# Row scores of two heads in two PSUM banks with one reducing read, the causal mask on TensorE, and first stores on two queues

**Trace summary.** One profiled execution on the slowest core, in us unless ns is written; L12 is line 12 of the kernel. 1 busy time (PEld: TensorE's weight loads), 2 busy tenths in 40 slices (PEclk: granted clock), 3 DMA queues, 4 the chain that ended last, 5 costly groups with the idle time before them and its releaser, 6 DMA issues.

```text
span 1578.6 us, 28016 instructions
## 1 busy us (share of the span) xinstructions
PE 1393.6 (88%) x10140; PEld 523.9 (33%) x10140; DVE 1216.7 (77%) x2972; ACT 1007.6 (64%) x1444; POOL 374.5 (24%) x791
## 2 busy tenths in 40 slices
PE   2578988998999999989999979999999999999495
PEld 1123333333322222322333433433333332344363
DVE  2578888788899999877977858999899998722232
ACT  2127776765778887765787545677877776775131
POOL 5241004402410000321330420133321041021514
PEclk9569999998999999998999988999999998999598
DMA  3633222131131111130131211021201110000000
GB/s 92 166 102 111 44 47 46 40 95 42 26 105 26 26 27 42 32 99 18 23 101 31 48 24 26 7 47 24 92 18 32 38 26 11 6 3 18 15 1 14
DMA packets 61081, 70.68 MB, mean 45 GB/s; under 512 B 18768, under 2 KB 33040, under 8 KB 60944
## 3 DMA queue, kind: packets, MB, share of 16 engines
q1 hardware_dynamic: 60944, 68.90, 17.5%
HBM read 35.97 MB, written 32.77 MB: 44 GB/s over the span
## 4 chain that ended last, share of the span: by engine, by line
PE 64%; DVE 16%; POOL 7%; ACT 5%; issue 4%; DMA 2%; SPq 2%; POOLq 0%; ACTq 0%; DVEq 0%
PE PS L533 20%; PE PS L493 12%; DVE mx L686 10%; PE PS L509 9%; PE PS L618 8%; PE PS L629 8%; ACT PR L868 3%; PE PS L552 2%; DVE bnst L697 2%; PE PS L471 2%; DMA L<-o_st 1%; SPq L1123 1%; DVE masked L683 1%; POOL rstd L983 1%; PE PS L516 1%
## 5 line engine op out<-in xcount | busy, mean ns | idle before, releaser
L686 DVE TENSOR_REDUCE mx<-PS 128x1 f32<-128x512 f32 x1280 | 804.7, 682 | 85.1 <-PE PS L493 82.2
L868 ACT ACTIVATE PR<-PS 128x1024 f32<-128x1024 f32 (+3 forms) x645 | 589.4, 927 | 257.6 <-PE PS L509 158.4
L533 PE MATMUL PS<-PR,vsb 128*32 128x512 f32 (+3 forms) x3584 | 447.4, 572 | 0.0
L493 PE MATMUL PS<-K,Q 48*128 48x512 bf16 (+3 forms) x1792 | 405.1, 376 | 47.9 <-DMA K<-k_st 23.2
L509 PE MATMUL PS<-Q,K 51*128 51x512 bf16 (+3 forms) x1792 | 319.0, 367 | 39.4 <-ACT PR L868 13.9
L493 PEld LDWEIGHTS PS<-K,Q 48*128 48x128 bf16 x1792 | 118.3, 94 | 462.9 <-DVE mx L686 155.7
L683 DVE CUSTOM_DVE_ANT_0 masked<-PS,causal 128x384 bf16<-128x384 f32 (+3 forms) x512 | 224.9, 486 | 59.9 <-PE PS L493 58.2
L870 ACT ACTIVATE PR<-PS 128x512 f32<-128x512 f32 (+3 forms) x251 | 141.6, 564 | 89.2 <-PE PS L509 71.2
L964 POOL CAST mparts<-nm 128x32 bf16<-128x32 f32 x32 | 6.8, 211 | 653.9 <-DVE nm L690 653.8
L813 DVE SCALAR_TENSOR_TENSOR acc<-PS,wt,acc 128x128 f32<-128x128 f32 x256 | 77.8, 345 | 108.1 <-PE PS L629 104.4
L509 PEld LDWEIGHTS PS<-Q,K 51*128 51x128 bf16 x1792 | 89.9, 95 | 213.0 <-DVE mx L686 62.0
(11 more groups left out here) (112 smaller groups left out, 949.6 us busy)
## 6 DMA issues: line engine op xcount, KB each, us to landing
q_st<-part SPq DMA_DIRECT2D x48, 256.0 KB, 3.4
k_st<-part SPq DMA_DIRECT2D x48, 256.0 KB, 4.0
Q<-q_st SPq DMA_DIRECT2D x64, 192.0 KB, 3.6
K<-k_st SPq DMA_DIRECT2D x64, 192.0 KB, 4.6
o_st<-OS SPq DMA_DIRECT2D x256, 18.0 KB
oT<-o_st SPq DMA_DIRECT2D x8, 512.0 KB, 4.6
X<-in_L_attn_x_dram SPq DMA_DIRECT2D x4, 512.0 KB, 5.2
out_dram<-acc SPq DMA_DIRECT2D x8, 256.0 KB, 2.3
```

What stands on the lines that cost most here:

```text
L493: nc.tensor.matmul(bank[:, 0:width], q[rows, g, qt * P:(qt + 1) * P], k[rows, g, half * CH:half * CH + width], start=True, stop=True).then ...
L533: ins = nc.tensor.matmul(PS[32 * h:32 * h + 32, AC, o:CH], vsb[j % VRING][:, kt, 9 * head:9 * head + 32], PR[t % PRING][:, h, o:CH], start ...
L686: V.tensor_reduce(top, bank[:, 0:width], AX.X, ALU.max, negate=True).then_inc(vector_taken, 1)
L868: A.activation(to[:, 2 * g:2 * g + 2, o:CH], PS[:, lo:hi + 1, o:CH], ACT.Exp).then_inc(scalar_taken, 1)
```

**Old kernel.**

| what | value |
|---|---|
| median of 3 runs | 1580.45 us (1575.44 to 1588.29) |
| profiled execution | 1580.87 us, span 1578.6 us |
| TensorE matmul busy | 1393.6 us (88%), 10140 instructions |
| VectorE busy | 1216.7 us (77%), 2972 instructions |
| ScalarE busy | 1007.6 us (64%) |
| chain that ended last | PE 64%, DVE 16%, POOL 7%, ACT 5%, issue 4% |
| 400 to 700 us | PE 277.77, DVE 279.45, ACT 230.10 us busy |
| 700 to 1000 us | PE 278.38, DVE 238.09, ACT 195.29 us busy |
| 1000 to 1300 us | PE 294.38, DVE 275.71, ACT 225.20 us busy |

**Reference program.**

```python
attn_logits = jnp.einsum('bghnd,bmhd->bghnm', q / HEAD_DIM ** 0.5, k)
attn_logits = jnp.where(causal[None, None, None, :, :], attn_logits, NEG_INF)   # first layer only
attn = jax.nn.softmax(attn_logits, axis=-1)
out = jnp.einsum('bghnm,bmhd->bghnd', attn, v)
...
scores = jnp.einsum('bqhd,bkhd->bhqk', q, k) * scale                            # second layer
probs = jax.nn.softmax(scores, axis=-1)
out = jnp.einsum('bhqk,bkhd->bqhd', probs, v).reshape(B, T, d)
```

**Change tried.** Row scores of two heads become one piece of two banks, with one semaphore increment. On diagonal blocks TensorE adds the mask with four more matmuls. VectorE reads both banks with one `tensor_reduce` that has two results if the banks are neighbours, and with two otherwise. The planner may give a row piece two banks that are not neighbours where that starts it over 0.1 us sooner. The clearing of the K buffers on VectorE moves from ahead of all steps to behind the first one. Of the first batch's parts, those of K are stored from ScalarE's queue, those of Q stay on SyncE's.

```diff
+APART = {"T": 0.2, "row": 0.1}
 ...
-        if piece[0] == "T":
+        if piece[0] in APART:
 ...
-            if at[1] + APART < at[0]:
+            if at[1] + APART[piece[0]] < at[0]:
                 first = any_two
-                reading += APART
+                reading += APART[piece[0]]
 ...
-        for r_ in range(0, 2):
-            width_ = ROWSOF[ORDER[u_][0]][4 * s_ + r_][2] / CH
-            banks.product(("row", u_, 4 * s_ + r_), "vector", 1, 0.11 * width_, 0.1 + 0.53 * width_)
+        width_ = ROWSOF[ORDER[u_][0]][2 * s_ + 0][2] / CH
+        banks.product(("row", u_, 2 * s_ + 0), "vector", 2, 0.25 * width_, 0.1 + 1.06 * width_)
 ...
-            def row_pair(t, first):
+            def row_pair(t, k):
 ...
+                diagonal = a == 0 and qt // 4 == half
                 q, k = QB[u % QRING], KB[u % QRING]
+                of = new_banks(("row", u, r))
                 for hp in range(2):
                     rows = slice(64 * hp, 64 * hp + ROWS)
-                    bank = new_narrow(("row", u, r + hp))
-                    nc.tensor.matmul(bank[:, 0:width], q[rows, g, qt * P:(qt + 1) * P],
-                                     k[rows, g, half * CH:half * CH + width],
-                                     start=True, stop=True).then_inc(vector_ready, 1)
+                    ins = nc.tensor.matmul(PS[:, of[hp], 0:width], q[rows, g, qt * P:(qt + 1) * P],
+                                           k[rows, g, half * CH:half * CH + width],
+                                           start=True, stop=not diagonal)
+                if diagonal:
+                    for part in (lower, upper):
+                        for hp in range(2):
+                            rows = slice(64 * hp, 64 * hp + 64)
+                            ins = nc.tensor.matmul(PS[:, of[hp], width - P:width], part[rows, 1, :], part[rows, 0, :],
+                                                   start=False, stop=part is upper)
+                ins.then_inc(vector_ready, 1)
 ...
-                if a == 0 and qt // 4 == half:
-                    no = vector_no[("row", u, r)]
-                    wait(dve, vector_taken, no - 1)
-                    V.tensor_tensor_reduce(masked[no % 2][:, 0:width], bank[:, 0:width], causal[:, CH - width:CH], -1.0, 3e38,
-                                           ALU.add, ALU.min, top).then_inc(vector_taken, 1)
+                lo, hi = HOME[("row", u, r)]
+                top = mx[a][parity(u)][:, qt, :, half].rearrange("p (r g) -> p r g", r=2)[:, :, g]
+                if hi == lo + 1:
+                    V.tensor_reduce(top, PS[:, lo:hi + 1, 0:width], AX.X, ALU.max, negate=True).then_inc(vector_taken, 1)
                 else:
-                    V.tensor_reduce(top, bank[:, 0:width], AX.X, ALU.max, negate=True).then_inc(vector_taken, 1)
+                    V.tensor_reduce(top[:, 0:1], PS[:, lo, 0:width], AX.X, ALU.max, negate=True)
+                    V.tensor_reduce(top[:, 1:2], PS[:, hi, 0:width], AX.X, ALU.max, negate=True).then_inc(vector_taken, 1)
 ...
-            for buf in KB:
-                ins = V.memset(buf[:, :, :], 1.0)
-            ins.then_inc(cleared, 1)
             for t in range(FIRST, END):
+                if t == FIRST + 1:
+                    for buf in KB:
+                        ins = V.memset(buf[:, :, :], 1.0)
+                    ins.then_inc(cleared, 1)
 ...
+                    if j == 0:
+                        act.wait_ge(parts_ready, 2)
+                        store_parts(act, j, 1)
```

More of the change, by code:

```diff
@@ L57, in rows_of @@
             if width > 0:
-                out += [(qt, half, width, g, hp) for g in range(2) for hp in range(2)]
+                out += [(qt, half, width, g) for g in range(2)]
     return out
@@ L214 @@
 HANDOVER = 0.4
-APART = 0.2
+APART = {"T": 0.2, "row": 0.1}
 class Banks:
@@ L282 @@
         u_, s_ = AT[t_ + LEAD]
-        for r_ in range(2, 4):
-            width_ = ROWSOF[ORDER[u_][0]][4 * s_ + r_][2] / CH
-            banks.product(("row", u_, 4 * s_ + r_), "vector", 1, 0.11 * width_, 0.1 + 0.53 * width_)
+        width_ = ROWSOF[ORDER[u_][0]][2 * s_ + 1][2] / CH
+        banks.product(("row", u_, 2 * s_ + 1), "vector", 2, 0.25 * width_, 0.1 + 1.06 * width_)
     if 1 <= t_ <= LAST:
@@ L330, in sandwich @@
         mhalf = sb("mhalf", [P, NT])
-        causal, masked = sb("causal", [P, CH]), [sb(f"masked{k}", [P, CH], BF16) for k in range(2)]
         X = sb("X", [P, B, N])
@@ L456, in sandwich, with store_parts @@
         ENDED = [chunks_ended(t) for t in range(LAST)]
+        def store_parts(eng, j, i):
+            a, b = PREPS[j]
+            st, which = ((q_st[a], QPARTS), (k_st[a], KPARTS))[i]
+            view = st.rearrange("(b u) j c d n -> b c (u j) d n", u=UPB)[b]
+            for c in range(NB):
+                eng.dma_start(view[c], parts[i][which[c]][:, :]).then_inc(parts_stored, 16)
         def pe_program(pe):
@@ L480, in maxima @@
                                     identb[:, :]).then_inc(vector_ready, 1)
-            def row_pair(t, first):
+            def row_pair(t, k):
                 u, s = AT[t + LEAD]
                 a = ORDER[u][0]
-                r = 4 * s + first
-                qt, half, width, g, _ = ROWSOF[a][r]
+                r = 2 * s + k
+                qt, half, width, g = ROWSOF[a][r]
                 if r == 0:
                     pe.wait_ge(qk_loaded[u % QRING], 64 * (u // QRING + 1))
+                diagonal = a == 0 and qt // 4 == half
                 q, k = QB[u % QRING], KB[u % QRING]
+                of = new_banks(("row", u, r))
                 for hp in range(2):
                     rows = slice(64 * hp, 64 * hp + ROWS)
-                    bank = new_narrow(("row", u, r + hp))
-                    nc.tensor.matmul(bank[:, 0:width], q[rows, g, qt * P:(qt + 1) * P],
-                                     k[rows, g, half * CH:half * CH + width],
-                                     start=True, stop=True).then_inc(vector_ready, 1)
+                    ins = nc.tensor.matmul(PS[:, of[hp], 0:width], q[rows, g, qt * P:(qt + 1) * P],
[8 more added lines that the diff above has]
+                ins.then_inc(vector_ready, 1)
             def scores(t, g):
@@ L652, in pe_program @@
                 if rows:
-                    row_pair(t, 2)
+                    row_pair(t, 1)
                 if 1 <= t <= LAST:
@@ L676, in row_max @@
                 a = ORDER[u][0]
-                qt, half, width, g, hp = ROWSOF[a][r]
-                bank = ready(("row", u, r))
-                top = mx[a][parity(u)][:, qt, 2 * hp + g, half:half + 1]
-                if a == 0 and qt // 4 == half:
-                    no = vector_no[("row", u, r)]
-                    wait(dve, vector_taken, no - 1)
-                    V.tensor_tensor_reduce(masked[no % 2][:, 0:width], bank[:, 0:width], causal[:, CH - width:CH], -1.0, 3e38,
-                                           ALU.add, ALU.min, top).then_inc(vector_taken, 1)
-                else:
-                    V.tensor_reduce(top, bank[:, 0:width], AX.X, ALU.max, negate=True).then_inc(vector_taken, 1)
+                qt, half, width, g = ROWSOF[a][r]
+                ready(("row", u, r))
+                lo, hi = HOME[("row", u, r)]
+                top = mx[a][parity(u)][:, qt, :, half].rearrange("p (r g) -> p r g", r=2)[:, :, g]
+                if hi == lo + 1:
+                    V.tensor_reduce(top, PS[:, lo:hi + 1, 0:width], AX.X, ALU.max, negate=True).then_inc(vector_taken, 1)
+                else:
+                    V.tensor_reduce(top[:, 0:1], PS[:, lo, 0:width], AX.X, ALU.max, negate=True)
+                    V.tensor_reduce(top[:, 1:2], PS[:, hi, 0:width], AX.X, ALU.max, negate=True).then_inc(vector_taken, 1)
                 if r == len(ROWSOF[a]) - 1:
@@ L836, in dve_program @@
                     u, s = AT[t + LEAD]
-                    for r in range(0, 2):
-                        row_max(u, 4 * s + r)
+                    row_max(u, 2 * s + 0)
                 for piece in side(t):
@@ L846, in dve_program @@
                     u, s = AT[t + LEAD]
-                    for r in range(2, 4):
-                        row_max(u, 4 * s + r)
+                    row_max(u, 2 * s + 1)
         def act_program(act):
@@ L1039, in pool_program @@
             G.memset(mhalf[:, :], -0.5)
-            G.memset(causal[:, :], 0.0)
             G.memset(whole[:, :, :], 0.0).then_inc(const_ready, 1)
@@ L1045, in pool_program @@
             G.affine_select(out=whole[:, 0, :], in_=whole[:, 0, :], compare_op=ALU.not_equal, fill=1.0,
-                            base=0, pattern=[[-1, P]], channel_multiplier=1)
-            G.affine_select(out=causal[:, CH - P:CH], in_=causal[:, CH - P:CH], compare_op=ALU.is_ge, fill=NEG,
                             base=0, pattern=[[-1, P]], channel_multiplier=1)
@@ L1115, in store_outputs @@
                                  ).then_inc(o_stored[c], 16)
[L1117 to L1123, removed]
```

(5 more changed lines are left out.)

**After the run.** Slower: a run takes 4.4% more time than it did.

The changed kernel takes 1647.68 us (median of 4 runs, 1641.3 to 1657.82) against 1577.95 us before: ratio 1.0439, 95% interval 1.0373 to 1.0505. Its profiled span is 1648.5 us.

What follows compares the result with a forecast made beforehand. TensorE and VectorE were taken to hold each other up through seven PSUM banks, neither alone the bound. Sum: 1580 - 35 (reads) + 15 (masks) + 5 (banks freed together) - 9 (opening) = 1556 us, range 1518 to 1594.

Steps and rivals of the forecast that it cites:

- the price of freeing two banks at once: Row scores, 120 to 1400 us: both banks of a pair freed together, after some 1.2 us, which adds 5 us.
- strongest way to slower: Row products need two free banks of seven: VectorE waits 0.1 us more at 896 pairs, masks fully on path; 1615 us; slower 0.18.
- VectorE's saving: Row reads: one instruction over two banks pays fixed cost once, 0.1 us for each of 896 pairs, 90 us; 35 us counted.
- Masks on TensorE: 256 diagonal pairs get four short products, 0.12 us each taken, 30 us on TensorE, half on the path: 15 us added.
- Opening: First 120 us: later clearing of K gives perhaps 5 us and the second queue 4 us; 9 us saved.
- The second queue: Opening: issuing stores is 6.6% of the first 120 us, 8 us; a second queue for them gives 4 us.

**Why the prediction was wrong.**

Forecast were 1556 us and 0.57 for faster; measured 1647.68 us, a ratio of 1.0439.

**Main cause.** The row scores of two heads became one piece of two PSUM banks, claimed together and freed together, and with that too few banks were left for two such pairs at a time. Seven banks are shared; two groups of transposed scores hold two each, so one row pair fits and a second doesn't. In a stretch of the second layer's attention without side work (16 steps of two pairs) TensorE could make the second pair of each step only after VectorE had read the first: its matmul for row scores waited 14.4 us for such reads, in 16 waits. VectorE, which had set the pace there at 40.01 busy of 40.14 us, then stood idle 9.3 of 48.88 us for the same 32 pairs. Shown from three sides: with one bank per head put back and all other parts of the change kept, the kernel took 1576.54 us (ratio 1.0000); with the pairs kept but read by two instructions, it took 1663.33 us; with the pairs and their read kept but transposed scores cut to one bank (half of them left out), 1554.03 us, VectorE busy 36.55 of 36.58 us in the same steps. The same cut in the kernel before brought 8 of these steps from 19.89 to 19.13 us, in the changed kernel from 24.27 to 18.10 us. Some 8 us of the loss, an estimate, go with a lower granted clock in two stretches (0.93 and 0.84, where the kernel with pairs and two reads had 1.00).

**The step that failed: the price of freeing two banks at once.** The prediction put it at 5 us, and its strongest way to slower at 0.1 us more idle time a pair. The kernel with pairs and two reads differs from the one with a bank per head only by the pairing; the ratios 1.0546 and 1.0000 set 5.5% between them, about 86 us. Idle time was 0.29 us a pair in the stretch without side work. The prediction named the right mechanism as the way to slower and added too little for it. Its sum priced a longer hold of banks, and the way to slower named the seven banks without adding up what is held at once: 2 + 2 + 2 + 2 is more than 7. The figure of that way, 1615 us, doesn't follow from its terms either: with 90 us of waits and 30 us of masks in place of 5 and 15, all on the path, the sum is 1580 - 35 + 30 + 90 - 9 = 1656 us. That this lies near 1647.68 us is in part luck: no run shows the masks at 30 us or VectorE's saving at 35.

**VectorE's saving: right mechanism, less than forecast.** 0.1 us was taken for each pair, and 35 us in all on the path. In 8 steps without side work, 16 pairs, the read with two results took 24.27 us and two reads of the same pairs 24.78 us, 0.03 us a pair; on the whole, 1647.68 against 1663.33 us, some 16 us. Where banks suffice, with transposed scores cut to one bank, 8 steps took 18.10 us with it and 19.13 us with single reads, 0.06 us a pair; against 19.89 us for single reads without the cut it would be 0.11 us. Single reads already overlap when they follow each other directly: 16 pairs in 19.89 us is 0.62 us a read, not 0.68.

**Masks on TensorE: 15 us forecast, less seen.** Without the mask products the changed kernel took 1642.28 us instead of 1647.68, with overlapping intervals and a lower granted clock in its causal units (0.94 against 1.00 in one), so that their price isn't settled. With one bank per head and the whole of the change's masking, the stretch from the second to the 31st copy of finished outputs on ScalarE took 481.80 us, 4.4 us more than before (477.38 us, at a granted clock of 0.98 against 1.00), and the stretch from there to the last copy as long as before (832.37 against 832.39 us). By this run the masking costs some 4 us, less what the masked reads of VectorE had cost.

**Opening: 9 us forecast, some 7 us came, all from one of the two parts.** The clearing moved behind the first statistics of x gave 6.8 us (they start at 5.12 instead of 11.93 us), more than the 5 us forecast, and the first loads of Q were issued 6.9 us sooner (39.73 instead of 46.60 us). The second queue, forecast at 4 us, gave nothing: before, from the first store's issue to the end of the last one on a single queue, 34.68 to 38.54 + 5.19 us, took 9.05 us; after, from 27.65 on one queue to 29.73 + 7.02 us on the other, 9.10 us. The Trainium skill, page DMA: Bandwidth & Descriptors, section Issuing engines are not separate DMA queues, says that issuing from several engines saves only the time to issue; here the trace shows that even this did not come, as each store's issue took longer.

**Where side work fills TensorE: the saving came, and the pairing took it back.** Behind the 31st copy of finished outputs on ScalarE (from 622.17 us before and 684.57 us after to the last copy), with TensorE busy 790 to 795 us, the time went from 832.39 to 838.07 us although VectorE's busy time fell from 661.45 to 637.43 us. With the pairs read by two instructions this part took 849.34 us, and with one bank per head 832.37 us, at the same granted clock of 0.97. So the read with two results was worth 11.3 us there, and the pairing cost 17.0 us.

The Trainium skill, page Perfetto Trace Analysis, section Matmuls, asks that independent groups of matmuls rotate through different PSUM banks, so that the read of one overlaps the next one's matmuls. The runs agree: in the changed kernel's plan 317 of 895 row pairs followed a pair that held one of their banks, and 8 steps without side work took 24.27 us instead of 19.89.

**What to carry to other kernels.**

Before two pieces of work are merged into one that holds two buffers, count the buffers of the whole loop: if the reader sets the pace, its next piece must fit beside the one that it reads and beside everything else that is held. Here 0.03 to 0.06 us saved on each pair were lost several times over by gaps of 0.29 us a pair in front of the reads. Where a merge is slow, give back the buffers by cutting a neighbour's share, as here with one-bank scores: if the gaps close, the merged instruction was never the trouble.

**What the runs showed of the hardware that was not expected.**

Issuing the same six stores of 256 KB took 5.19 us behind six others on SyncE's queue and 7.02 us on ScalarE's beside SyncE's six, which took 4.97 instead of 3.82 us; the DMA view of 20 to 60 us gives 5.1 us to landing instead of 3.9 us. On ScalarE's queue it took 7.02 to 7.09 us in all five kernels with two queues. Two lines of the timeline after (engine queue, line, issues):

```profile
27.65 4.97 SPq L461 DMA_DIRECT2D q_st<-part  x6
...
29.73 7.02 ACTq L461 DMA_DIRECT2D k_st<-part  x6
```

The same in the timeline before:

```profile
34.68 3.82 SPq L1123 DMA_DIRECT2D q_st<-part  x6
38.54 5.19 SPq L1123 DMA_DIRECT2D k_st<-part  x6
```

And with transposed scores in one bank (half of them left out), the older kernel ran at a granted clock of 0.80 from 120 to 400 us where it had 0.96 without that cut; why is left open.
